# Expert weights fetched by GpSimd gathers in a decoder layer with a mixture of experts

### What does this kernel compute?

```python
def step(acc, ew):
    w1, w2, g = ew
    h = jnp.square(jax.nn.relu(xf @ w1.T)) @ w2.T
    return (acc + g[:, None] * h, None)
acc, _ = jax.lax.scan(step, jnp.zeros_like(xf), (W1, W2, gate.T))
moe_out = acc.reshape(B, Tlen, C).astype(hidden_tensor.dtype)
shared = jnp.square(jax.nn.relu(hidden_tensor @ Ws1.T)) @ Ws2.T
return shared + moe_out
```

### Which lines change?

The row numbers of each side (0 to 127 for side 0, 128 to 255 for side 1) are put into a tile `w_rows`. Each fetch is an indirect DMA that GpSimd issues: partition p receives the 2 KB row that `w_rows[p, side]` names. After each w2 split GpSimd adds 256 to the numbers of that side (or sets them again with an iota, where the second half of the tokens begins), waits for the sum, and issues the gather. SyncE no longer loads weights. The first two gathers are issued by GpSimd before its first turn.

```diff
@@ SyncE @@
-            for i in range(2):
-                sp.dma_start(w_sb[i][:], experts[i]).then_inc(w_loaded[i], 16)
...
-            def load_weights(j, it):
-                for side in range(2):
-                    sp.wait_ge(w2_split, it * 2 - 1 + side)
-                    sp.sem_inc(passed, 1)
-                    sp.dma_start(w_sb[side][:], experts[j * 2 + side]).then_inc(w_loaded[side], 16)
...
                 with sp.Fori(ROUTED * k + 1, ROUTED * k + ROUTED + 1) as j:
-                    load_weights(j, j)
                     load_roots(j, 0, j)
@@ GpSimd @@
+            def fetch(side, e, again):
+
+                pool.wait_ge(w2_split, e + 1)
+                pool.sem_inc(passed, 1)
+                if again:
+                    nc.gpsimd.iota(w_rows[:, side:side + 1], pattern=[[0, 1]], base=side * P, channel_multiplier=1).then_inc(rows_set, 1)
+                else:
+                    nc.gpsimd.tensor_scalar(w_rows[:, side:side + 1], w_rows[:, side:side + 1], 2 * P, None,
+                                            ALU.add).then_inc(rows_set, 1)
+                pool.wait_ge(rows_set, e + 3)
+                pool.sem_inc(passed, 1)
+                gather(side)
+
+            def gather(side):
+                nc.gpsimd.indirect_dma_start(w_sb[side][:].rearrange("p a t -> p (a t)"), None,
+                                             experts.rearrange("e p a t -> (e p) (a t)"),
+                                             bass.IndirectOffsetOnAxis(ap=w_rows[:, side:side + 1].bitcast(U32), axis=0))\
+                  .then_inc(w_loaded[side], 16)
...
                         if roots:
                             step(roots, "root", 2 * side + w)
-
+                    if more:
+                        fetch(side, e, again)
+
+            for i in range(2):
+                nc.gpsimd.iota(w_rows[:, i:i + 1], pattern=[[0, 1]], base=i * P, channel_multiplier=1).then_inc(rows_set, 1)
+            pool.wait_ge(rows_set, 2)
+            for i in range(2):
+                gather(i)
             for turn in turns(pool):
...
-            with pool.Fori(2 * ROUTED, NE) as it:
+            with pool.Fori(2 * ROUTED, NE // 2 - 1) as it:
                 split(it)
+            split(NE // 2 - 1, again=True)
+            with pool.Fori(NE // 2, NE - 1) as it:
+                split(it)
+            split(NE - 1, more=False)
```

More of the change, by code:

```diff
@@ L29 @@
 F32R = mybir.dt.float32r
+I32 = mybir.dt.int32
+U32 = mybir.dt.uint32
 BF16 = mybir.dt.bfloat16
@@ L239, in decoder_layer @@
         zeros = sb("zeros", [P, 512], BF16)
+        w_rows = sb("w_rows", [P, 2], I32)
         ones = sb("ones", [64, (NE - E) * B * T // 64])
@@ L283, in decoder_layer @@
         groot_loaded = [sem("groot_loaded0"), sem("groot_loaded1")]
+        rows_set = sem("rows_set")
         w1_hi_done, w2_hi_done = sem("w1_hi_done"), sem("w2_hi_done")
@@ L431, in _ @@
             with sp.Fori(0, 2) as j:
-                load_weights(j, j + NE // 2)
                 load_roots(j, 1, j + NE // 2)
@@ L490, in step, with split @@
                     nc.gpsimd.tensor_tensor(root_gates[:, at], gates[:, at], exponents[:, at], ALU.pow).then_inc(root_done, 1)
-            def split(it, roots=None, sides=range(2)):
+            def fetch(side, e, again):
[14 more added lines that the diff above has]
+                  .then_inc(w_loaded[side], 16)
+            def split(it, roots=None, sides=range(2), again=False, more=True):
                 for side in sides:
```

### What did one profiled run look like?

How to read it: one execution, slowest core, us unless ns; L and a number is a source line. 1 busy time by engine, 2 the same in 40 slices (tenths; PEclk the granted TensorE clock), 3 DMA queues, 4 the chain that set the end, 5 groups by cost and what they waited for, 6 DMA issues and landing times.

```text
span 1008.4 us, 18906 instructions
## 1 busy us (share of the span) xinstructions
PE 866.2 (86%) x6141; PEld 692.2 (69%) x6144; DVE 598.8 (59%) x1397; ACT 430.3 (43%) x821; POOL 363.7 (36%) x510
## 2 busy tenths in 40 slices
PE   2667898788878888888787778999999999999997
PEld 1454666566656665666555547888889989999996
DVE  5245666686767666877676535544644555554554
ACT  1113455445545554555444363433444434444442
POOL 5111103343324332443243244363364333434331
PEclk8659999999999999999999799999999999999999
DMA  6112211221222112212220023434444454344432
GB/s 196 38 41 67 58 53 45 70 56 50 57 58 59 47 54 61 59 48 58 57 62 24 24 66 113 128 114 137 125 136 134 143 174 144 125 149 143 145 125 94
DMA packets 73153, 89.21 MB, mean 88 GB/s; under 512 B 10416, under 2 KB 55232, under 8 KB 73024
## 3 DMA queue, kind: packets, MB, share of 16 engines
q1 hardware_dynamic: 73056, 88.37, 28.9%
q0 software_dynamic: 32, 0.02, 0.0%
HBM read 59.23 MB, written 2.38 MB: 61 GB/s over the span
## 4 chain that ended last, share of the span: by engine, by line
PE 64%; SPq 17%; DVE 8%; DMA 4%; issue 3%; ACT 2%; POOL 1%; DVEq 0%; ACTq 0%; POOLq 0%
PE bank L1138 19%; PE bank L1126 18%; SPq L385 10%; PE bank L966 6%; PE bank L1067 4%; PE bank L976 4%; DMA XQ<-xqk_lo 3%; DVE xnegmax L782 3%; SPq L379 3%; PE bank L1014 2%; PE bank L956 2%; PE bank L1034 2%; PE bank L989 2%; PE bank L996 1%; DVE xqk_full L811 1%
## 5 line engine op out<-in xcount | busy, mean ns | idle before, releaser
L782 DVE TENSOR_REDUCE xnegmax<-bank 128x2 f32<-128x512 f32 x256 | 169.5, 684 | 85.5 <-PE bank L966 84.1
L1126 PE MATMUL bank<-XQ,Q 128*128 128x512 f32 x816 | 211.4, 394 | 3.8 <-DVE logits L837 1.1
L579 ACT ACTIVATE xprobs<-bank 128x512 f32<-128x512 f32 x256 | 146.1, 599 | 146.0 <-PE bank L976 141.3
L1138 PE MATMUL bank<-Q,K 128*128 128x256 f32 x1088 | 201.8, 283 | 5.7 <-DVE XK L877 5.7
L854 DVE SCALAR_TENSOR_TENSOR xprobs<-bank,probs 128x512 f32<-128x512 f32 x136 | 93.9, 690 | 169.1 <-PE bank L1126 159.8
L1138 PEld LDWEIGHTS bank<-Q,K 128*128 128x128 f32 x1088 | 177.2, 189 | 20.0 <-issue 4.8
L634 ACT ACTIVATE K<-xprobs 128x512 fp32r<-128x512 f32 x136 | 86.2, 633 | 203.7 <-DVE xprobs L854 203.6
L1126 PEld LDWEIGHTS bank<-XQ,Q 128*128 128x128 f32 x816 | 143.6, 188 | 28.8 <-issue 3.4
L1138 PE MATMUL bank<-Q,XK 128*128 128x256 f32 x544 | 153.6, 282 | 0.0
L966 PE MATMUL bank<-XK,XQ 128*128 128x256 f32 x512 | 112.1, 313 | 39.2 <-DMA XQ<-xqk_lo 20.8
L976 PE MATMUL bank<-XQ,XK 128*128 128x512 f32 x256 | 116.4, 477 | 21.9 <-DMA XQ<-xmax_lo 19.0
(11 more groups left out here) (124 smaller groups left out, 1001.8 us busy)
## 6 DMA issues: line engine op xcount, KB each, us to landing
probs<-gates_dram SPq DMA_DIRECT2D x68, 512.0 KB, 3.8
w_sb<-experts SPq DMA_DIRECT2D x68, 256.0 KB, 2.7
K<-qk_hi SPq DMA_DIRECT2D x64, 64.0 KB, 2.4
Q<-qk_hi SPq DMA_DIRECT2D x64, 64.0 KB
XK<-xqk_hi SPq DMA_DIRECT2D x32, 128.0 KB, 3.1
XQ<-xqk_hi SPq DMA_DIRECT2D x128, 32.0 KB
ctx<-ctx_in SPq DMA_DIRECT2D x16, 128.0 KB, 2.1
K<-qk_lo SPq DMA_DIRECT2D x32, 64.0 KB, 2.4
```

Source lines behind the costliest of these rows:

```text
L579: nc.scalar.activation(xprobs[:, kt, h:h + 2, :], exp_ring[slot][:] .rearrange("p (h t) -> p h t", h=2), ACT.Exp, scale=XSCALE).then_inc(e ...
L782: nc.vector.tensor_reduce(to, scores, AX.X, ALU.max, negate=True).then_inc(scores_max, 1)
L1126: mm = pe.matmul(bank[4 + u][:], r(w[side][:, c, :]), r(xs[:, c, at:at + 512]), start=(i == 0), stop=(i == len(parts) - 1))
L1138: mm = pe.matmul(bank[tile // 2][:, (tile % 2) * D:(tile % 2 + 1) * D], r(a[u][:, t * P:(t + 1) * P]), r(w[side][:, 2:4, :]), start=False, ...
```

### How long did it take before?

| what | value |
|---|---|
| time, median of 3 runs | 1008.05 us (1007.49 to 1011.18) |
| time of the profiled execution | 1010.39 us |
| its span in the profile | 1008.4 us |
| TensorE (PE) busy over the span | 866.2 us, 86% |
| GpSimd (POOL) busy over the span | 363.7 us, 36% |
| PE busy from 600 to 700 us | 93.67 us |
| PE busy from 700 to 800 us | 96.80 us |
| PE busy from 800 to 900 us | 99.81 us |
| POOL busy from 800 to 900 us | 39.81 us |
| DMA busy share from 800 to 900 us | 0.46, at 150 GB/s |
| longest sum of PE waits from 590 to 1008 us | 5.7 us, 7 times, for VectorE (DVE) at L877 |

### What did the forecast say?

The prediction took TensorE to set the time where the fetches are, and GpSimd's chain at the start; 1008 us plus 3 us at the start plus 1 us in the loop gave 1012 us, range 1008.5 to 1021 us.

### Did it help?

The kernel now needs 1.4% more time.

The kernel became slower. With the gathers it takes 1023.59 us (median of 4 runs, 1022.5 to 1026.66) against 1008.65 us before; the ratio is 1.0142, with a 95% interval of 1.0122 to 1.0161, so some 14 us were lost (14.3 us by the ratio, 14.9 us between the medians). The profiled execution took 1022.5 us, with a span of 1020.5 us against 1008.4 us.

What follows compares the result with a forecast made beforehand.

Steps and rivals of the forecast that it cites:

- the sum: Whole kernel: 1008 us before, plus 3 us at the start and 1 us in the expert loop, gives 1012 us.
- the loop's 66 gathers are hidden, save perhaps 1 us where the late roots make GpSimd dense: Expert loop: GpSimd, busy 40 of 100 us, has room for the gathers; at most about 1 us is lost.
- 6.5 us a side: Expert loop: one side's turn lasts 6.5 us, in which GpSimd's work grows from 2.3 to about 4.5 us.
- 4 us to spare: Expert loop: a first-half split begun at 700.65 us is used by TensorE only at 705.87 us, after 1.2 us of work.
- 1 to 1.5 us: Expert loop: what the row-number update and GpSimd's issue add to a gather, put from its plain DMA of 0.78 us.
- some 2 us: Expert loop: how long the gather holds up the first-half split that follows it on GpSimd.
- The landing: Expert loop: plain loads land in 2.7 us; gathered data lands some 5 us after the split, just about in time.
- The start: Kernel start: two iotas, a wait and two gathers before the first reciprocal root cost about 3 us, with nothing given back.
- SyncE, freed of the weights, sends the gate rows earlier and VectorE's waits shrink: Faster side: this saves more than the start costs, about 1005 us; chance of over 0.5% faster 0.03.
- some 15 us: From 600 us on: the sum of all TensorE's waits in the old kernel, none of them for weights.
- a gather that slows VectorE: Slower side: VectorE's ops slow beside a gather, 1 us a pair being 34 us; chance of over 0.5% slower 0.40.
- 40% here: From 600 us on: GpSimd is busy only 40 of 100 us, against TensorE's 94 to 99.8.

### Why was the prediction wrong?

The main cause of the slowdown is GpSimd's time in two pairs of experts, where it computes the late roots of the gates beside its splits. With the fetches there as well it delivers the split weights too late: TensorE waits 6.4 us and then runs at the low clock for a few microseconds, and the expert loop takes 406.1 us and not 395.8 us. Putting a GpSimd operation of 2.26 us, whose result nothing reads, behind every split of the old kernel, with no gather at all, made the loop 407.0 us long and the kernel 1023.31 us; shortening only the late roots, with all gathers kept, made the loop 398.0 us long.

GpSimd in the first of these pairs in the old kernel, and TensorE's first use (668.07 us) of the split that ends at 666.77 us; below, the same two marks in an undisturbed pair (784.68 and 788.33 us):

```profile
659.48 2.10 POOL L490 TENSOR_TENSOR root_gates<-gates,exponents 128x8 f32<-128x8 f32 x1
662.77 0.40 POOL L505 CAST Q<-w_sb 128x256 fp32r<-128x256 f32 x1 [1.20 <-PE bank L1138]
...
663.95 1.65 POOL L490 TENSOR_TENSOR root_gates<-gates,exponents 128x8 f32<-128x8 f32 x1
665.54 0.40 POOL L505 CAST Q<-w_sb 128x256 fp32r<-128x256 f32 x1
666.02 0.75 POOL L507 TENSOR_TENSOR Q<-w_sb,Q 128x256 fp32r<-128x256 f32 x1
666.73 1.64 POOL L490 TENSOR_TENSOR root_gates<-gates,exponents 128x8 f32<-128x8 f32 x1
...
668.07 1.54 PE L1126 MATMUL bank<-XQ,Q 128*128 128x512 f32 x6
...
784.68 0.74 POOL L507 TENSOR_TENSOR Q<-w_sb,Q 128x256 fp32r<-128x256 f32 x1
...
788.33 1.54 PE L1126 MATMUL bank<-XQ,Q 128*128 128x512 f32 x6
```

- **The forecast 1012 us, the measured 1023.59 us.** The direction of the sum (a little slower) was right and the size was not: 4 us were forecast, 14 us came.
- **The step that failed: "the loop's 66 gathers are hidden, save perhaps 1 us where the late roots make GpSimd dense".** The loop lost 10.3 us and not 1 us. I had named the place and priced it without reading GpSimd's rows there. They showed it full before the change: in the first such pair the old kernel's splits and roots follow one another from 657.15 to 672.38 us with a single idle time of 1.20 us. Four half splits of 1.15 us and four roots of 1.64 to 2.10 us are 11.6 us of work. A pair lasts 4 x 2.81 = 11.25 us of TensorE's time (the expert matmul groups in undisturbed rows start 2.81 us apart), and not 13 us, as the forecast had it with 6.5 us a side, from a stretch with disturbances in it. Two fetches of 2.3 us make the work 16.2 us.
- **The spare time was misread too.** The forecast gave a split "4 us to spare" before TensorE uses it. In those rows TensorE was held up by the router of a late batch. In undisturbed rows of the old kernel the spare time is 2.9 us (785.42 to 788.33 us), and in the pair with the roots 1.3 us (666.77 to 668.07 us). So one fetch of 2.3 us leaves some 0.5 us in the undisturbed pairs (the changed kernel's traces show 0.50 to 0.55 us there), and in the pair with the roots it does not fit. An estimate from these rows: two fetches, 4.6 us, and a second root that is 0.45 us longer, less the idle 1.2 us and the spare 1.3 us, come 2.55 us too late; the wait measured there is 2.54 us.
- **The clock added to it.** After the wait of 2.54 us the next six matmuls took 2.91 us and not 1.55 us, at a granted clock of 0.51. In each of the two stretches the wait is 3.2 us; the slow matmuls add 1.6 us (in the first, the group behind the wait and the next start 2.71 us apart where 1.38 us is usual, and the groups after it lose another 0.3 us). Two times 4.8 is 9.6 of the 10.3 us. With waits of at most 0.9 us (SyncE loading in these two pairs) the granted clock stayed at 1.00. The Trainium skill, "TensorE: Matmul & The Clock Gate", Part 1, says of this gate that "the default state is throttled, and activity releases the throttle"; by that rule, the trace agrees: the gap of 2.54 us in TensorE's work is followed by matmuls at 1.2 GHz.
- **The rest of the loop was judged rightly, with less room than was thought.** 1.1 us for the gather and about 2.3 us for a whole fetch were near what was forecast (1 to 1.5 us and "some 2 us"), and outside the two pairs TensorE waits nowhere for a split. In the run with short late roots the loop is 2.2 us longer than before, 1.7 us of that being waits in the two pairs; so by this comparison all the other gathers of the loop cost about half a microsecond together.
- **The landing was no cause.** The gather lands in 3.4 us, the plain load took 2.7 us. In the changed kernel no wait in the loop ends with that data.
- **The start was judged rightly, as far as the runs can tell.** 3 us were forecast. VectorE's first tile came 3.0 us later. Moving the two gathers behind the first root gave 3.2 us between the medians of two comparisons (1023.59 and 1020.37 us), and 3.0 us within one (1017.33 and 1014.38 us, both with SyncE loading in the two pairs). In the seven traces the loop begins on average at 603.4 us with gathers first and at 600.7 us without. Each of these is near its own scatter; together they support the full cost and speak against most of it being given back.
- **The two other ways that the forecast named.** One was that SyncE, freed of the weights, sends the gate rows earlier and VectorE's waits shrink. TensorE's waits for VectorE at L877 fell from 5.7 to 5.3 us, and no more came of it. (From 600 us on the old kernel's waits of TensorE that the profile names sum to 9.5 us, not to some 15 us; none was for weights.) The other was a gather that slows VectorE. It did not: the subtraction at L877, 0.80 us on average before, took 0.69 us after.
- **What stays open.** With the first two gathers behind the first root and SyncE loading in the two pairs (1014.38 us), the kernel is still 0.53% slower (0.24 to 0.82%), 5 us. The trace places 3.9 us of it in the loop, 3.0 us as waits: the row sums of 0.2 us and the gathers in the pair before the roots are still there, but I did not remove them one by one. Of the 14 us in all, 10.3 us in the loop and 3 us at the start are placed; about 1 us is not.

### What carries over to other kernels?

An engine with a low busy share can be the one that has no time. Before giving work to it, find the densest stretch of its timeline, and set its work there against the period of the engine that it feeds; a mean over the whole stage (40% here) says nothing on that. Take the period and the spare time from undisturbed rows. Price a wait of TensorE above its length when the granted clock falls behind it: here waits of 2.3 to 2.5 us did that, and 3.2 us of waits cost 4.8 us; waits of up to 1.4 us for a split did not.

### What did the runs show of the hardware that was not expected?

- A fetch holds GpSimd for twice the time of its gather: 0.20 us idle, 0.22 us for the row sum, 0.81 us until the gather begins, 1.1 us for the gather. The second gather at the start, with nothing to wait for, began 0.30 us after the first; what the 0.81 us consist of was not tried.
- A VectorE operation was long beside a GpSimd memset: the first normalised tile takes 4.47 us before and 4.48 us after, against a median of 0.41 us for that line. It began 0.09 us after GpSimd's memset of 3.5 us and ended within 0.1 us of the end of GpSimd's clearing, in both traces. The Trainium skill, "SBUF — State Buffer", section "Who interferes with whom", has VectorE and GpSimd share a port pair that one of them holds for a whole instruction. This case's trace fits that, though the operation lasted past the end of the first memset (9.89 us before, the operation until 10.92 us); no run here took the memset away, so the cause is not shown.
- The first late root of a pair takes 2.1 us and the later ones 1.65 us in the old kernel; in the changed one the first two take 2.16 and 2.09 us. Why was not looked for.
- The gather's landing, 3.4 us against the plain load's 2.7 us, differs in the direction that the Trainium skill gives in "DMA: Bandwidth & Descriptors", Specifications, where the first byte comes after about 1 us by GpSimd's path and 0.6 us by SyncE's.
